# Edge counts of a two-layer graph network: spans of five destinations in two slots of their own, fp16 counts copied by VectorE

**Trace summary.** One profiled execution on the slowest core, in us unless ns is written; L12 is line 12 of the kernel. 1 busy time (PEld: TensorE's weight loads), 2 busy tenths in 40 slices (PEclk: granted clock), 3 DMA queues, 4 the chain that ended last, 5 costly groups with the idle time before them and its releaser, 6 DMA issues.

```text
span 555.1 us, 8077 instructions
## 1 busy us (share of the span) xinstructions
PE 527.4 (95%) x3093; PEld 454.1 (82%) x3094; DVE 396.7 (71%) x662; ACT 225.3 (41%) x418; POOL 75.1 (14%) x69
## 2 busy tenths in 40 slices
PE   3989999999799999999999999999999999999996
PEld 3889898988788888989877888888778888888885
DVE  4837858559999898997586555655489887777633
ACT  5764335125754544444863332223132332222302
POOL 2372113000000000000000000000016232222410
PEclk9999999999899999999999999999999999999999
DMA  9862331313021123222395111110003232222221
GB/s 262 216 194 83 109 105 38 111 27 79 1 75 57 57 62 125 75 76 75 109 343 185 37 38 37 39 37 2 0 1 105 81 99 69 68 67 74 72 74 40
DMA packets 19805, 47.25 MB, mean 85 GB/s; under 512 B 3908, under 2 KB 8387, under 8 KB 19636
## 3 DMA queue, kind: packets, MB, share of 16 engines
q1 hardware_dynamic: 19761, 46.67, 27.7%
HBM read 31.30 MB, written 15.36 MB: 84 GB/s over the span
## 4 chain that ended last, share of the span: by engine, by line
PE 79%; DVE 9%; ACT 6%; DMA 3%; issue 2%; SPq 0%; DVEq 0%; ACTq 0%
PE ps L1186 10%; PE ps L1438 9%; PE ps L1440 8%; PE ps L1439 8%; PE ps L1347 8%; PE ps L1419 5%; PE ps L1421 5%; PE ps L1420 5%; PE ps L1304 5%; DMA wg_raw<-in_L_gnn_W 2%; PE ps L1390 2%; PE ps L1392 2%; PE ps L1391 2%; ACT counts L569 1%; PE ps L1402 1%
## 5 line engine op out<-in xcount | busy, mean ns | idle before, releaser
L1438 PE MATMUL ps<-h_hi,att_hi 125*125 125x512 f32 (+1 forms) x190 | 73.5, 387 | 0.0
L1439 PE MATMUL ps<-h_lo,att_hi 125*125 125x512 f32 (+1 forms) x190 | 72.6, 382 | 0.0
L1440 PE MATMUL ps<-h_hi,att_lo 125*125 125x512 f32 (+1 forms) x190 | 72.5, 382 | 0.0
L1419 PE MATMUL ps<-wg,gT_hi 128*125 128x512 f32 x160 | 64.0, 400 | 1.2 <-DVE wg L993 1.1
L1421 PE MATMUL ps<-wg,gT_lo 128*125 128x512 f32 x160 | 63.0, 394 | 0.0
L1420 PE MATMUL ps<-wg,gT_hi 128*125 128x512 f32 x160 | 63.0, 394 | 0.0
L1347 PE MATMUL ps<-msg_hi,adj_hi 125*125 125x288 f32 x200 | 56.7, 307 | 0.0
L547 ACT CAST adj_hi<-ps 125x400 fp32r<-125x400 f32 (+1 forms) x65 | 32.0, 492 | 59.0 <-PE ps L1304 59.0
L1347 PE MATMUL ps<-msg_lo,adj_hi 125*125 125x286 f32 x200 | 51.6, 297 | 0.0
L1186 PE MATMUL ps<-w_hi,hT_hi 128*125 128x430 f32 x128 | 46.4, 362 | 0.1
L1186 PE MATMUL ps<-w_hi,hT_lo 128*125 128x430 f32 x128 | 45.9, 358 | 0.0
(11 more groups left out here) (216 smaller groups left out, 1139.0 us busy)
## 6 DMA issues: line engine op xcount, KB each, us to landing
xt<-in_x SPq DMA_DIRECT2D x10, 448.0 KB
xh_scratch<-xt SPq DMA_DIRECT2D x10, 448.0 KB
xt<-xh_scratch SPq DMA_DIRECT2D x10, 448.0 KB
x_scratch<-xt SPq DMA_DIRECT2D x10, 448.0 KB
x1t<-x_scratch SPq DMA_DIRECT2D x10, 448.0 KB
xr<-x_scratch SPq DMA_DIRECT2D x10, 448.0 KB
out_x<-xr SPq DMA_DIRECT2D x19, 224.0 KB
wg_raw<-in_L_gnn_W SPq DMA_DIRECT2D x8, 512.0 KB, 9.4
```

Source lines behind the costliest of these rows:

```text
L1419: M.matmul(to, hi, wg[k][:, 0, cut], start=n == 0, stop=False)
L1438: M.matmul(to, hi[:, s, :], h_hi[:, s, cut], start=s == 0, stop=False)
L1439: M.matmul(to, hi[:, s, :], h_lo[:, s, cut], start=False, stop=False)
L1440: return M.matmul(to, lo[:, s, :], h_hi[:, s, cut], start=False, stop=s == TILES - 1)
```

**Timings so far.**

- median of 3 runs: 555.28 us (555.07 to 557.53)
- profiled execution: 556.9 us, span 555.1 us
- PE busy: 527.4 us (95%)
- VectorE (DVE) busy: 396.7 us (71%)
- ScalarE (ACT) busy: 225.3 us (41%)
- GpSimd (POOL) busy: 75.1 us (14%)
- granted TensorE clock, mean: 0.996

**Task.**

```python
h = relu(layernorm(x))
norm_x = t5_layer_norm(h, ln_weight)
out = norm_x @ W_root + bias                     # 1024 -> 286
for r in range(2):
    w = (edge_type == r)
    sums = segment_sum((norm_x[src] @ W_rel[r]) * w[:, None], dst, N)
    cnt = segment_sum(w, dst, N)
    out = out + sums / maximum(cnt, 1.0)[:, None]
x = x + h + elu(out) @ wo_weight
h = relu(layernorm(x)) @ W
e = exp(-leaky_relu((h @ a_l)[src] + (h @ a_r)[dst]))
rowsum = segment_sum(e, src, N)
h_prime = segment_sum(e[:, None] * h[dst], src, N)
out = x + elu(h_prime / (rowsum[:, None] + eps))
```

**Modification.** A window is now five destinations, not ten, and has two slots of 128 edges of its own, not four chunks of 125 shared with its neighbours; five windows make a group, and five groups a tile of 125 destinations, where 13 groups made two tiles. VectorE packs key and source of each edge into one number. The list of these is stored to DRAM, written there a second time as 1,296 overlapping spans of 256 edges that begin every 32, and GpSimd fetches one span for each window by an indirect DMA; TensorE transposes the spans into slots. VectorE then unpacks them, and a count of the edges found, subtracted from their number, takes the place of the table of chunks. The code for the case that edges are left over is another one too; the inputs here do not take it. ScalarE evicts each counts group once, to fp32r, and VectorE makes the fp16 copy from that one in SBUF (`halved`). The ring has eight buffers at first and six after, the order of the lists is another, and the key work between the tiles of the first stage is replaced.

```diff
-    WD = 10
+    WD = 5
...
-    FIXED = 4
+    SLOTS = 2
     SRCS = 128
-    RING, MORE = 3, 2
+    RING, MORE, FIRST = 4, 2, 2
...
-    WIDE = 2 * WC
-    HOT = WIDE + 2 * SRCS
...
-    OF_TILE = (range(0, 6), range(6, 13))
+    WIDE = SLOTS * WC
+    HOT = WIDE + SLOTS * SRCS
+    GW = 5
+    NG = T // (GW * WD)
+    GC = GW * WC
...
+    STEP, SPAN, SPANS = 32, SLOTS * P, 1296
+    LISTED = STEP * (SPANS - 1) + SPAN
+    assert NG * GW * WD == T and STEP * SPANS >= E and LISTED - E > SPAN
...
+            def store_list():
+                sp.wait_ge(S["list_rdy"], 1)
+                sp.dma_start(list_dram[0:E].rearrange("(g p e) -> p g e", g=CG, p=CP), comb[:]).then_inc(S["list_out"], 16)
+                sp.wait_ge(S["more_consts"], 1)
+                sp.dma_start(list_dram[E:LISTED].rearrange("(o e) -> o e", o=1), nothing[:]).then_inc(S["list_out"], 16)
+            def spread_list():
+                sp.wait_ge(S["list_out"], 32)
+                sp.dma_start(spans_dram[:], bass.AP(list_dram.tensor, list_dram.offset, [[STEP, SPANS], [1, SPAN]])).then_inc(S["spans_out"], 16)
+                sp.dma_start(xlist[:], list_dram[0:E].rearrange("(p c) -> p c", c=CHUNKS)).then_inc(S["xlist_in"], 16)
...
+                if t == 5:
+                    store_list()
+                if t == 6:
+                    spread_list()
...
+            def gather_windows():
+                pool.wait_ge(S["span_rdy"], 1)
+                pool.wait_ge(S["spans_out"], 16)
+                for h in range(2):
+                    G.indirect_dma_start(win[:, h, :], None, spans_dram[:], bass.IndirectOffsetOnAxis(span_of[:, h:h + 1], 0)).then_inc(S["win_in"], 16)
...
+            pipeline((residual, 0), steps=(AHEAD, TILES - 2))
+            gather_windows()
+            pipeline((residual, 0), steps=(TILES - 2, TILES))
...
+            def counts_evicted(t, b, g, usual=False):
+                n = nth(t, g)
+                if usual:
+                    act.wait_ge(S["hot_used"], done(n))
+                else:
+                    act.wait_ge(S["x_used"], (n + 1) * CHUNKS + 1)
+                if g == 0:
                     act.wait_ge(S["s_ps"], room(t))
                     act.wait_ge(S["c_ps"], 3 * room(t))
-                    A.copy(columns(adj_hi, p), counts_bank(p))
-                    A.copy(columns(adj_16, p), counts_bank(p)).then_inc(S["win_out"], 1)
+                bank_of = counts_bank(NG * b + g)
+                A.copy(columns(adj_hi, b, g), bank_of).then_inc(S["win_out"], 1)
...
-                pipeline((counted(0), 0), (y_split, 2), (counted(1), 0), (counted(2), 0), (counted(3), 0),
-                         (counted(4), 0), (counts_part(0), 1), (elu, 1), (counted(5), 0), (counts_part(1), 1), (counted(6), 0), (counts_part(2), 1), opening=split_wo, before=2, steps=(0, TILES))
+                pipeline((counted(0), 0), (y_split, 2), (counted(1), 0), (counts_part(0), 1), (counted(2), 0), (elu, 1), (counts_part(1), 1),
+                         (counted(3), 0), (counts_part(2), 1), (counted(4), 0), opening=split_wo, before=2, steps=(0, TILES))
...
+            def floors(to, of, width):
+                link(V.tensor_scalar(to, of, 1.0 / width, 0.5 / width - 0.5, ALU.mult, ALU.add))
+                link(V.tensor_scalar(to, to, ROUND, -ROUND, ALU.add, ALU.add))
+            def quotients():
                 dve.wait_ge(S["edges_in"], 48)
                 link(V.tensor_copy(edges_f[:], edges_i[:]))
...
+                floors(quot[:, 0], edges_f[:, 1], WD)
+                floors(quot[:, 1], edges_f[:, 0], T)
+            def listed():
+                link(V.scalar_tensor_tensor(comb[:], quot[:, 0], float(WC - WD), edges_f[:, 1], ALU.mult, ALU.add))
+                link(V.scalar_tensor_tensor(comb[:], edges_f[:, 2], float(TILES * WD), comb[:], ALU.mult, ALU.add))
+                link(V.scalar_tensor_tensor(comb[:], quot[:, 1], float(WD), comb[:], ALU.mult, ALU.add))
+                link(V.scalar_tensor_tensor(comb[:], comb[:], float(SRCS), edges_f[:, 0], ALU.mult, ALU.add))
+                V.scalar_tensor_tensor(comb[:], quot[:, 1], -float(T), comb[:], ALU.mult, ALU.add).then_inc(S["list_rdy"], 1)
...
+            def picks():
+                dve.wait_ge(S["more_consts"], 1)
+                dve.wait_ge(S["last_in"], 32)
+                V.tensor_copy(qb[:, :, 0:T], quot[:, 0])
+                V.tensor_reduce(most[:], quot[:, 0], AX, ALU.max)
+                link(V.tensor_copy(last_q[:, 0], last_i[:, :, 1]))
+                floors(last_q[:, 1], last_q[:, 0], WD)
+                for g in range(CG):
+                    last = V.tensor_scalar(below[:, g], iw[:], last_q[:, 1, g:g + 1], None, ALU.is_gt)
+                link(last)
+                for g in range(CG):
+                    last = V.scalar_tensor_tensor(pick[:, g], iw[:], most[:, g:g + 1], below[:, g], ALU.is_le, ALU.mult)
+                last.then_inc(S["picks_rdy"], 1)
...
+            def spans_of_windows():
+                dve.wait_ge(S["rows_rdy"], 1)
+                row_of = ps[0:T, 6, 0:2 * P].rearrange("p (h c) -> p h c", h=2)
+                link(V.tensor_tensor(few[:], row_of[:, :, 0:T], wid[:].unsqueeze(2).broadcast_to([T, 2, T]), ALU.is_lt))
+                link(V.tensor_reduce(begin[:, 0], few[:], AX, ALU.add))
+                link(V.tensor_copy(begin[:, 1], row_of[:, :, T]))
+                link(V.scalar_tensor_tensor(begin[:, 1], row_of[:, :, T + 1], float(CP), begin[:, 1], ALU.mult, ALU.add))
+                link(V.scalar_tensor_tensor(begin[:, 2], begin[:, 1], float(T), begin[:, 0], ALU.mult, ALU.add))
+                floors(begin[:, 3], begin[:, 2], STEP)
+                link(V.tensor_scalar(begin[:, 3], begin[:, 3], 0.0, float(SPANS - 1), ALU.max, ALU.min))
+                V.tensor_copy(span_of[:], begin[:, 3]).then_inc(S["span_rdy"], 1)
...
+            def unpacked(key, source, packed, scratch):
+                link(V.tensor_scalar(scratch, packed, 1.0 / SRCS, 0.5 / SRCS - 0.5, ALU.mult, ALU.add))
+                link(V.tensor_scalar(scratch, scratch, ROUND, -ROUND, ALU.add, ALU.add))
+                key(scratch)
+                return V.scalar_tensor_tensor(source, scratch, -float(SRCS), packed, ALU.mult, ALU.add)
+            def window_keys():
+                dve.wait_ge(S["wkeyp_rdy"], 1)
+                by_slot = lambda ap: ap.rearrange("p (w j) -> p j w", j=SLOTS)
+                two = lambda ap: ap.rearrange("p (j w) -> p j w", j=SLOTS)
+                link(unpacked(lambda k: link(V.tensor_tensor(by_slot(wkey[:, 0]), k, two(woff[:]), ALU.add)),
+                         by_slot(wkey[:, 1]), two(bank(7, P, SLOTS * WINDOWS)), two(kk[:, 0])))
+                link(V.tensor_scalar(kk[:, 1], wkey[:, 0], 0.0, None, ALU.is_ge))
+                link(V.scalar_tensor_tensor(kk[:, 2], wkey[:, 0], float(WC), kk[:, 1], ALU.is_lt, ALU.mult))
+                V.tensor_reduce(found[:], kk[:, 2], AX, ALU.add).then_inc(S["found_rdy"], 1)
+                dve.wait_ge(S["found_rdy"], 1)
+            def missing():
+                dve.wait_ge(S["total_rdy"], 1)
+                V.tensor_scalar(table[:], bank(6, 1, 1), -1.0, float(E), ALU.mult, ALU.add).then_inc(S["table_rdy"], 1)
...
+            def rows_of(n):
+                to = hots(n)
+                keys = [wkey[:, k, n * GW * SLOTS:(n + 1) * GW * SLOTS].rearrange("p (c k) -> p c k", k=SLOTS).unsqueeze(2) for k in range(2)]
+                numbers = lambda m: iota[:, 0:SLOTS * m].rearrange("p (j k) -> p j k", k=SLOTS).unsqueeze(1).broadcast_to([P, GW, m, SLOTS])
+                if n >= RING + FIRST + MORE:
+                    dve.wait_ge(S["hot_used"], buffer_free(n))
+                V.tensor_tensor(to[:, :, 0:WIDE].rearrange("p c (j k) -> p c j k", k=SLOTS), keys[0].broadcast_to([P, GW, WC, SLOTS]),
+                                numbers(WC), ALU.is_equal)
+                V.tensor_tensor(to[:, :, WIDE:HOT].rearrange("p c (j k) -> p c j k", k=SLOTS), keys[1].broadcast_to([P, GW, SRCS, SLOTS]),
+                                numbers(SRCS), ALU.is_equal).then_inc(S["hot_ready"], 1)
...
+            def halved(g):
+                def group(t, b, d):
+                    if g == 0:
+                        dve.wait_ge(S["c_ps"], 3 * room(t))
+                    dve.wait_ge(S["win_out"], done(nth(t, g)))
+                    whole = lambda adj: adj[:, :, T * b + GW * WD * g:T * b + GW * WD * (g + 1)]
+                    V.tensor_copy(whole(adj_16), whole(adj_hi).bitcast(F32)).then_inc(S["win_16"], 1)
+                return group
 
             def one_hots(g):
-                def group(t, b, d):
-                    if g < len(OF_TILE[b]) and t > 0:
-                        rows_of(d, OF_TILE[b][g], RING + MORE)
-                return group
+                return lambda t, b, d: rows_of(nth(t, g)) if nth(t, g) >= RING + FIRST else None
...
-            with dve.If_eq(flags["dve"], 0):
```

(203 more changed lines are left out.)

190 lines of the change are left out of this document (37 added, 153 removed).

**Estimate beforehand.** The prediction took TensorE and VectorE together to bound the counting stage. Savings of 12 us (matmuls), 2 (early gap) and 1 (key work), less 3 for waits, made 12 us, so 543 us, with a range of 535 to 556.

**Effect.** The edit saved 4.3% of the run time.

The changed kernel takes 532.19 us (median of 4 runs, 530.44 to 533.11) against 555.8 us before: ratio 0.9567, 95% interval 0.9533 to 0.9601, so 23.6 us are gone. The profiled span is 530.3 us against 555.1.

A forecast was written before the change was run, and what follows sets the result against it.

The forecast's parts named there:

- The price of a matmul: Counting stage, TensorE: a 100-column counting matmul takes 0.065 us instead of 0.09, saving 1.25 us a tile, 12 us over ten.
- VectorE's load: Counting stage: one-hot rows 7.4 us a tile instead of about 10.5, fp16 copies add 3, load stays some 13.6.
- The rival of the forecast: VectorE's copies take 1.2 us each, making VectorE 16.6 us a tile and the time about 565 us; slower given 0.15.
- ScalarE's eviction is mostly off the path: Counting stage: ScalarE loses one of its two evictions, mostly off the path; no saving in the sum.
- VectorE as the cap of the gain: Counting stage: VectorE's load, unchanged at some 13.6 us a tile, limits what the change can save.
- The gap early in the stage should shrink by 2 us: Early counting stage, where VectorE's one-hot rows hold TensorE back: the gap shrinks, saving 2 us.
- The key work: Fewer small matmuls of the key work save 1 us.
- The store, the spread and the fetch by GpSimd: Storing, spreading and fetching the spans should be hidden behind the products of the first stage; no cost in the sum.
- The charge of 3 us for waits on VectorE's copies: Counting stage: transposes now wait for VectorE's fp16 copies, costing 3 us, most of it at the end of the stage.

**Why the prediction was wrong: right direction, half the size.**

The kernel went from 555.8 to 532.2 us where 543 was forecast, with a range down to 535.

**Main cause.** In the steady part of the counting stage TensorE sets the pace (between the message products of the third and the ninth tile it is busy 89.2 of 92.7 us before and 76.1 of 76.1 after), and the 500 counting matmuls got half as long: 0.0925 us each with 200 columns (eight in 0.74 us), 0.047 us with 100 (ten in 0.47 us). That is 50 x 0.0455 = 2.3 us a tile. TensorE's waits behind ScalarE, 0.55 us a tile (96.4 us busy in the 100 us from 160), ended as well; the forecast had put them at nothing. 15.45 - 2.3 - 0.55 = 12.6, and 12.69 us was measured; over the six tiles between the third and the ninth this makes 16.6 of the 24.8 us by which the profiled spans differ. Issuing each counting matmul twice in the changed kernel put 2.2 us a tile back, and 18 us on the whole. TensorE's shorter matmuls were necessary and not sufficient: three of four matmuls shortened in the old kernel, alone, saved only 6.8 us, as TensorE then waited more for ScalarE, 6.2 us in 90 against 3.6. What ended these waits is in part the second eviction (0.5 us a tile, both ways); the rest falls to VectorE's lighter work or to the new order of the lists, and no run parts these two.

**The price of a matmul: mis-sized.** The prediction set 0.065 us for 100 columns, between the half price of 0.045 and 0.079 for the transposes of counts, and so 1.25 us a tile instead of 2.3. For the six steady tiles that is 7.5 us, and 16.6 were measured: most of the miss lies there. The 0.079 was the group's busy time divided by its count. In that sum each short burst also counts the end of its last matmul, which overlaps the work that follows: one record lasts 221 ns, but the chain shows eight such transposes in 0.46 us, 0.057 us each. In a burst the price goes with the columns: 0.47 us for ten of 100 columns, 0.46 us for eight of 126, 0.74 us for eight of 200 are all 0.46 to 0.47 ns a column. The Trainium skill, TensorE: Matmul & The Clock Gate, section Back-to-back issue gap, gives N / 2.4 + 2.5 ns for the gap of an isolated matmul, and a measured 81 ns at 128 columns for a sustained stream of pairs of weight load and matmul. These bursts have a weight load for each matmul and still lie near the first: 44 ns by it and 47 measured at 100 columns, 55 and 57 at 126, 86 and 92 at 200. The 81 ns do not fit this trace, and the measurement decides.

**VectorE's load: wrong, by a misread size.** The forecast held VectorE at 13.6 us a tile, as before, and made that the cap of the gain. It charged 0.6 us for copies of 1,000 elements. A group is 25 destinations times 20 blocks (ten of sources for each relation), 500 elements, and the copy took 415 ns, 2.1 us a tile and not 3. The comparisons came out as forecast, 1.49 us a group. The load is 12.5 us a tile (58.97 us busy in the 60 from 160, times 12.69 / 60), just under TensorE's 12.7. The rival of the forecast, copies of 1,000 elements at 1.2 us each, did not happen: 415 ns for 500 elements lies on the line through the two comparisons, 0.52 ns an element and some 0.15 us besides.

**"ScalarE's eviction is mostly off the path": wrong.** With the second eviction taken out of the old kernel alone it ran in 552.95 against 556.4 us, with a tile 0.5 us shorter; put back into the changed kernel it made a tile 0.5 us longer. Though ScalarE was busy under half the time, its eviction stood between the last matmul of a group and the bank or counts that TensorE waited for. In the time of the whole changed kernel that move shows as 1.4 us, within the measurement's uncertainty.

**VectorE as the cap of the gain: not shown.** Halving the 200-column comparisons in the old kernel changed nothing (556.42 us). With shorter matmuls and one eviction in the old kernel a tile took 13.96 us with VectorE at 98%, but TensorE's waits there stood behind ScalarE. VectorE's old load of 13.6 us a tile could not have fitted into the 12.69 us of the changed kernel, so its relief was needed for that much. How much of the step from 13.96 to 12.69 us is its doing is open: the fourth matmul of each window, shortened too, accounts for 0.6 us, and the new order of the lists came with it. Adding work to VectorE in the changed kernel was not tried.

**"The gap early in the stage should shrink by 2 us": right that VectorE sets it, wrong that the gap shrinks.** VectorE's work stands in the chain up to 140.7 us before and up to 151.5 us after, and the counting matmuls issued twice moved the third tile's message product by 0.7 us only. That product comes 5.5 us sooner after the end of the first stage. But TensorE's idle time in this stretch grew, from 4.0 to 5.5 us: the stretch got shorter as VectorE had less to do, while TensorE's work fell by 7 us. The sum came out near all the same, by luck: by then 160 of the 500 counting matmuls are done, for which the forecast had 4 us besides its 2. A tile's rows and copies are 9.5 us now, and its rows were 10.5 before; six groups made ahead can belong to this too, and how the 5.5 us divide was not measured.

**The key work: right sign, 3.5 us and not 1.** The small matmuls of the key work between the tiles of the first stage took 5.1 us of TensorE before, 2.1 us of it in nine of 500 columns, and 1.3 us after. Up to the end of the first stage's products TensorE was idle 11.2 us before and 11.4 after, so the difference in its work came off the path.

**The store, the spread and the fetch by GpSimd: right, hidden.** No DMA of theirs stands in the chain, and TensorE is busy 20.00 of 20 us from 80 to 100, when GpSimd issues the fetches (83.94 to 86.85 us) and TensorE transposes the spans (98.70).

**The charge of 3 us for waits on VectorE's copies: too high.** TensorE waited 0.6 us for them. The end of the stage gives back 1.3 us, in which the load of the last weights is the link: 13.70 us in the chain against 12.24 before.

**What to carry to other kernels.**

For many small matmuls in a row, take the price from a burst in the chain of waits (its duration divided by its count), not from a group's busy time divided by its count: here 0.057 us against 0.079. A change to one engine is worth what the other engines' waits allow, so add up each engine's work for one period, with element counts read from the code's sizes, and look for short work on a half-idle engine that sits between two pieces of the busiest one. With three of four matmuls shortened a tile gave 0.9 us, with one eviction less 0.5 us, with both 1.5 us; the whole change, with the fourth matmul, VectorE's lighter work and another order of the lists, gave 2.8 us.

**What the runs showed of the hardware.**

A comparison on VectorE took seven times as long while GpSimd was adding. In the changed kernel the first of three equal TENSOR_SCALARs took 2.49 us, the others 0.34, and GpSimd's addition ran from 72.30 to 74.70. These are one line's view and the timeline of each engine:

```profile
L782 DVE TENSOR_SCALAR below<-iw,last_q x3: 339/340/2492, 72.4 to 75.0; 110x250 bf16<-110x250 f32 x3
```

```profile
72.30 2.40 POOL L432 TENSOR_TENSOR xt<-ht,xt 125x1024 f32<-125x1024 f32 x1 [7.88 <-ACT ht L496]
```

In the kernel before, an operation of two SBUF inputs took 2.71 us, where the one ahead of it, of the same shape, took 0.50:

```profile
83.94 0.50 DVE L827 SCALAR_TENSOR_TENSOR cand<-cand,cidx 125x330 f32<-125x330 f32 x1
84.36 2.71 DVE L828 SCALAR_TENSOR_TENSOR cand<-cidx,cand 125x330 f32<-125x330 f32 x1
```

```profile
84.19 2.53 POOL L408 TENSOR_TENSOR xt<-ht,xt 125x1024 f32<-125x1024 f32 x1 [8.39 <-ACT ht L466]
```

Both ended within 0.4 us after GpSimd's. The Trainium skill, SBUF — State Buffer, section Who interferes with whom, says that the two engines share a pair of ports, and that whichever issues first has it for the whole instruction while the other is blocked; the trace agrees, with GpSimd's addition first by 0.07 and 0.17 us. It cost a little here: the slowed comparison stands in the changed kernel's chain, on VectorE ahead of the low part (`hT_lo`) that TensorE needed next, and TensorE waited 0.5 us for that.

```profile
72.37 3.02 DVE below L782 x3
...
76.67 1.18 DVE hT_lo L849 x2
...
77.99 1.04 PE ps L1246 x8
```

The granted clock fell after TensorE had stood idle for 3.7 us, its longest idle time in the counting stage. Stretches of 4 us after the change:

```profile
core 0: us, PE busy (x), PEclk, DMA share, GB/s
...
132.00:136.00 4.00, 0.33 (x8) 1.00 0.00 0
136.00:140.00 4.00, 4.00 (x25) 0.57 0.00 0
```

TensorE was busy 0.33 us of four, and then ran at a mean of 0.57, much of it at 1.2 GHz; the message product in it took 3.60 us, against 2.68 to 2.77 in the tiles that follow. So the wait at the start of the stage made the product after it some 0.9 us longer. Whether that reached the end is not shown: with the counting matmuls issued twice the mean granted clock was 1.00 from 120 to 153 us, and the third tile's product began no sooner.
